# Six of sixteen recurrence units finish with the Newton step done ahead of the numerator, one unit later

**Trace summary.** How to read it: one execution, slowest core, us unless ns; L and a number is a source line. 1 busy time by engine, 2 the same in 40 slices (tenths; PEclk the granted TensorE clock), 3 DMA queues, 4 the chain that set the end, 5 groups by cost and what they waited for, 6 DMA issues and landing times.

```text
span 642.0 us, 6218 instructions
## 1 busy us (share of the span) xinstructions
PE 557.3 (87%) x2030; PEld 375.3 (58%) x2030; DVE 517.5 (81%) x601; ACT 396.7 (62%) x485; POOL 304.1 (47%) x209
## 2 busy tenths in 40 slices
PE   4888998941598988988599998959999998999998
PEld 2343434311465555555488886647788766788886
DVE  6999999889999999989796799798989988311112
ACT  6567557969988988595576675376586547111110
POOL 5895786443333333330386685665888464000000
PEclk9998998975798998999699999998999999999999
DMA  8000000020000000000401100242220011500001
GB/s 273 33 2 1 31 34 2 0 78 13 13 13 12 13 12 22 3 17 17 148 27 72 49 18 17 66 131 83 82 66 18 17 66 54 176 1 1 0 1 65
DMA packets 16384, 28.04 MB, mean 44 GB/s; under 512 B 2464, under 2 KB 4000, under 8 KB 16352
## 3 DMA queue, kind: packets, MB, share of 16 engines
q1 hardware_dynamic: 16352, 27.65, 13.0%
HBM read 19.25 MB, written 8.39 MB: 43 GB/s over the span
## 4 chain that ended last, share of the span: by engine, by line
PE 28%; DVE 24%; issue 14%; POOL 7%; ACT 4%; DVEq 0%; ACTq 0%; POOLq 0%
PE ps_u L1173 10%; PE ps_d L1214 9%; DVE ring L1410 9%; PE ps_g L1173 9%; DVE ring L1446 3%; POOL packed L1092 2%; DVE s_rounds L1300 2%; POOL packed L1096 1%; POOL km_rounds L1080 1%; ACT ring L706 1%; DVE s_rounds L1291 1%; DVE packed L687 1%; DVE ps_u L1282 1%; ACT L910 1%; DVE act_h L1422 1%
## 5 line engine op out<-in xcount | busy, mean ns | idle before, releaser
L706 ACT ACTIVATE ring<-packed,lut_in,lut_d 128x1536 f32<-128x1536 uint8 (+1 forms) x104 | 144.2, 1460 | 21.3 <-DVE ring L1410 21.3
L1173 PE MATMUL ps_g<-xh,wh 128*128 128x512 f32 x144 | 62.0, 430 | 47.3 <-POOL wl L1129 38.4
L1410 DVE COPY_PREDICATED ring<-ps_b,ring 128x3072 f32<-128x3072 uint8 (+1 forms) x26 | 79.3, 3097 | 0.8 <-PEq L223 0.8
L1282 DVE TENSOR_TENSOR ps_u<-act_h,ps_u 128x512 f32<-128x512 f32 x35 | 24.2, 690 | 68.8 <-PE ps_u L1173 68.6
L949 ACT ACTIVATE hh<-ps_u 128x512 fp32r<-128x512 f32 x35 | 20.9, 598 | 83.0 <-DVE ps_u L1282 83.0
L1173 PEld LDWEIGHTS ps_g<-xh,wh 128*128 128x128 f32 x144 | 28.9, 201 | 62.8 <-POOL wl L1129 45.1
L910 ACT ACT_TABLE_LOAD x48 | 61.6, 1283 | 0.9
L1173 PE MATMUL ps_g<-xh,wl 128*128 128x512 f32 x144 | 59.9, 416 | 0.0
L1173 PE MATMUL ps_g<-xl,wh 128*128 128x512 f32 x144 | 59.9, 416 | 0.0
L1173 PE MATMUL ps_u<-xh,wh 128*128 128x512 f32 x144 | 57.9, 402 | 1.2 <-DVE hl L1287 1.2
L1173 PE MATMUL ps_u<-xh,wl 128*128 128x512 f32 x144 | 57.1, 397 | 0.0
(11 more groups left out here) (239 smaller groups left out, 1412.8 us busy)
## 6 DMA issues: line engine op xcount, KB each, us to landing
kb_rounds<-in_k SPq DMA_DIRECT2D x16, 256.0 KB, 2.6
packed<-in_idx SPq DMA_DIRECT2D x11, 192.0 KB, 2.3
kb_first<-in_k SPq DMA_DIRECT2D x8, 256.0 KB, 4.4
xb_first<-in_x SPq DMA_DIRECT2D x8, 256.0 KB, 4.9
base_rounds<-in_x SPq DMA_DIRECT2D x8, 256.0 KB, 3.1
xs_rounds<-x_scratch SPq DMA_DIRECT2D x8, 256.0 KB, 2.9
y<-xs_rounds SPq DMA_DIRECT2D x8, 256.0 KB, 2.1
xs_rounds<-in_x SPq DMA_DIRECT2D x8, 256.0 KB, 2.9
```

What stands on the lines that cost most here:

```text
L706: return nc.scalar.activation(dst, bit0, ACT.Identity, bias=v["lut_in"][:, 2 * n:2 * n + 1], scale=v["lut_d"][:, n:n + 1])
L1173: ins = nc.tensor.matmul(out, w[at][:, a], m[:, c, :], start=c == 0 and n == 0, stop=c == CC - 1 and n == 2)
L1282: V.tensor_tensor(ps_u[:, :], act_h, ps_u[:, :], ALU.mult).then_inc(S["h_full"], 1)
L1410: V.copy_predicated(even, mask[:, None, :].to_broadcast([P, 2, mask.shape[1]]), odd).then_inc(pairs_done, 1)
```

**Starting point.**

| what | value |
|---|---|
| median of 3 runs | 643.95 us |
| profiled execution | 643.83 us, span 642.0 us, mean granted clock 0.952 |
| PE / DVE busy over the span | 557.3 us (87%) / 517.5 us (81%) |
| ACT / POOL busy over the span | 396.7 us (62%) / 304.1 us (47%) |
| DVE / ACT / POOL busy in 30 to 48 us | 16.82 / 10.99 / 17.50 of 18 us |
| in 48 to 64 us | 15.12 / 11.56 / 8.71 of 16 us |
| in 64 to 96 us | 31.72 / 17.02 / 25.20 of 32 us |
| in 96 to 128 us | 29.48 / 28.02 / 16.69 of 32 us |
| in 128 to 140 us | 8.46 / 8.79 / 7.52 of 12 us |

**Computes.**

```python
def recurrence(r, k, v, w, u, time_emb):           # v is k here
    tf = sigmoid(sum(time_emb, -1))
    decay = exp(-exp(w)) * (0.5 + 0.5 * tf)
    ek = exp(minimum(k, 30)); ekv = ek * v
    nf, df = scan(ekv, ek, decay)                  # forward:  a = a * decay + x_t
    nb, db = scan_reversed(ekv, ek, decay)
    euk = exp(minimum(u + k, 30))
    num = nf + nb - ekv + euk * v
    den = df + db - ek + euk
    return sigmoid(r) * (num / maximum(den, 1e-8)) * (0.8 + 0.2 * tf)

h = recurrence(x, k, k, w0, u0, cond)              # layer 0
s = softmax(h @ router_w.T + router_b); tw, ti = top_k(s, 8)
x = x + h * sum(tw) + einsum("tk,tkh->th", tw, expert_bias[ti])
h = recurrence(x, k, k, w1, u1, cond)              # layer 1
x = x + (silu(h @ lut[gate].T) * (h @ lut[up].T)) @ lut[down].T
```

**Change tried.** For units 4, 5, 6, 7, 12 and 13 (all of layer 1) ScalarE forms den x rec - 2 with an Identity that adds a constant, POOL multiplies the reciprocal by it, and VectorE's finish is one operation instead of two. ScalarE's part stands before the denominator of the next unit, POOL's after `cap`, `lift` and `gate_base0` of the next turn. VectorE's finish of such a unit moves from the end of turn u+1 to turn u+2, between its denominator scans and its numerator scans.

```diff
+    EARLY = [4, 5, 6, 7, 12, 13]
 # ScalarE
+            def rest_of(u):
+                q = u % NQ
+                act.wait_ge(S["newton"], u + 1)
+                nc.scalar.activation(dr[q][:, :], dr[q][:, :], ACT.Identity, bias=v["least"][:, 2:3]).then_inc(S["rest_ready"], 1)
...
+                if u - 1 in EARLY:
+                    rest_of(u - 1)
                 act.wait_ge(S["den_sum"], u + 1)
                 if u >= NQ:
                     act.wait_ge(S["newton"], u - NQ + 1)
-                    act.wait_ge(S["quotient"], u - NQ + 1)
+                    act.wait_ge(S["ratio_done"], u - NQ + 1)
 # POOL
+            def refined(u):
+                q = u % NQ
+                pool.wait_ge(S["rest_ready"], EARLY.index(u) + 1)
+                nc.gpsimd.tensor_tensor(rec[q][:, :], rec[q][:, :], dr[q][:, :], ALU.mult).then_inc(S["refined"], 1)
...
                 if u >= 1:
                     gate_base0(u - 1)
+                if u - 1 in EARLY:
+                    refined(u - 1)
                 lower(u)
 # VectorE, finish(u)
                 dve.wait_ge(S["num_sum"], u + 1)
+                if u in EARLY:
+                    dve.wait_ge(S["refined"], EARLY.index(u) + 1)
+                    V.scalar_tensor_tensor(out=base1_of[r][:, c, :], in0=ps_num[u % 2][:, :], scalar=osc2[:, r:r + 1],
+                                           in1=rec[q][:, :], op0=ALU.mult, op1=ALU.mult).then_inc(S["ratio_done"], 1)
+                    return
 # VectorE, turn u
                 scan_pair(ek[c], fd[q], bd[q], d, S["den_scans"])
+                if u - 2 in EARLY:
+                    finish(u - 2)
...
                 scan_pair(ekv[c], fn[q], bn[q], d, S["num_scans"])
...
-                if u >= 1:
+                if u >= 1 and u - 1 not in EARLY:
                     finish(u - 1)
```

More of the change, by code:

```diff
@@ L70, in build @@
         osc2 = sb("osc2", [P, B])
-        least = sb("least", [P, 2])
+        least = sb("least", [P, 3])
         packed = sb("packed", [P, 7 * WJ], U8)
@@ L110, in build @@
             e_ready e_capped t0_ready den_scans den_part num_scans num_half den_sum num_sum den_ready den_full lifted num_full ln_done
-            recip_done newton quotient ratio_done base0_ready logits_done l0_chain top_done exps_done picked picked_hi
+            recip_done newton rest_ready refined quotient ratio_done base0_ready logits_done l0_chain top_done exps_done picked picked_hi
             picked_lo pick_done spread_done mix_done mix_half mixed x1_ready t1_ready base1_ready x_hi x_lo gate_done up_done
@@ L332, in _ @@
             constants_act(nc, v, act)
-            act.wait_ge(v["pool_consts"], 5)
+            act.wait_ge(v["pool_consts"], 6)
             ek_of(0, 0)
@@ L573, in finish @@
                                        in1=rec[q][:, :], op0=ALU.mult, op1=ALU.mult).then_inc(S["quotient"], 1)
-                dve.wait_ge(S["quotient"], u + 1)
+                dve.wait_ge(S["quotient"], u + 1 - sum(n < u for n in EARLY))
                 dve.wait_ge(S["newton"], u + 1)
@@ L1554, in constants_pool @@
     nc.gpsimd.memset(v["least"][:, 1:2], DEN_MIN).then_inc(pool_consts, 1)
-    pool.wait_ge(pool_consts, 4)
+    nc.gpsimd.memset(v["least"][:, 2:3], -2.0).then_inc(pool_consts, 1)
+    pool.wait_ge(pool_consts, 5)
     nc.gpsimd.affine_select(out=ident[:, :], in_=ident[:, :], compare_op=ALU.not_equal, fill=1.0, base=0,
@@ L1561, in constants_pe @@
     pe.wait_ge(v["consts_in"], 48)
-    pe.wait_ge(v["pool_consts"], 5)
+    pe.wait_ge(v["pool_consts"], 6)
     nc.tensor.matmul(v["ps_a"][:, 0:B], v["ones"][:, :], v["cond_t"][:, :], start=True,
```

**Predicted.** The prediction took VectorE to bound the first stage up to 126 us, its last turns hanging on ScalarE; +2.4 to 3 us by turn 9 and ScalarE's 0.6 end it some 3 us later: 643.95 + 3.1 = 647.0 us, range 644.8 to 648.8.

**After the run.** New time over old: 1.0041, so close to no change.

The kernel after takes 647.46 us (median of 7 runs, 646.60 to 647.76) beside 643.96 us before (7 runs, 643.33 to 646.18): ratio 1.0041, 95% interval 1.0028 to 1.0054, so 3.5 us slower. The profiled execution took 647.76 us.

The account below looks back on a forecast made before the run.

Parts of the forecast that it names:

- The stall in turn 6: VectorE, between turn 6's scan pairs, waits 2.9 us for POOL's product of unit 4, expected at about 48.5 us.
- The router's exps behind it: In turn 6 VectorE's cap, ScalarE's router exps and VectorE's reciprocal come late, so turn 7 starts 1.9 us late.
- Turns 7 and 8: VectorE gains nothing over both turns, since the split of the router's picked weights waits for ScalarE.
- Turn 9: VectorE gets one added finish of 0.65 us; delay then +2.4 us, perhaps 3 with a POOL wait at unit 7.
- The end of the stage: First stage's last turns: savings of units 12 and 13 only lengthen VectorE's wait; ScalarE's chain grows about 0.6 us.
- Passed on by the next stage: The VectorE-bound second stage passes on the first stage's delay of some 3 us: 647.0 us.
- The rival: Set up for the experiments: each of six converted units costs about a sixth of the 3.5 us; no chance given.
- The other rival: Without the turn 6 stall, VectorE's savings reach the end: 641.6 us predicted, about 641 in experiments; chance of faster 0.10.

**Why the kernel became slower, and where the prediction held.**

The change makes the kernel 3.5 us slower. Main cause: the Newton step of unit 4, moved to ScalarE and POOL, is wanted by VectorE between the scan pairs of turn 6, and POOL, without a gap there, comes to it only after two operations for the next unit (`cap`, 1.48 us, and `lift`, 1.27 us). VectorE stood idle for 2.94 us, once, and everything that hangs on turn 6 followed. With unit 4 alone converted the kernel took 646.42 us against 644.16 before (1.2 to 3.5 us slower), with the other five 645.74 (1.0 to 2.3 us slower). Converting those five has a cost of its own: VectorE's filled gaps became waits, POOL's added products met operations of VectorE, and ScalarE's added operation for unit 13 stands in the last, ScalarE-bound turns.

The stall is not the only bound on turn 6. With VectorE's finish moved behind the cap the stall was gone, and turn 7 still began 1.52 us later than before, instead of 2.69. Of that, 0.51 us stands at VectorE's reciprocal, which then waited 3.14 us for ScalarE, whose chain had one more operation (0.73 us) and no gap. The other 1.01 us are the two router multiplies behind it (1.11 and 1.37 us instead of 1.04 and 0.42), beside POOL's `lift` and its new product for unit 5. With unit 4 left as it was and the other five converted, that longer multiply alone made turn 7 0.99 us late.

The ledger by the starts of VectorE's turns, before against after:

| stretch | difference |
|---|---|
| turn 5: two operations and a wait for POOL gone | -1.69 us |
| turn 6: stall +2.94, wait for the router's exps +1.38 (2.02 for 0.64), the router's two multiplies +0.49, one finish operation instead of two -0.80, small differences +0.37 | +4.38 us |
| turn 7 (6.77 to 7.30): one finish operation less, a new wait of 1.18 us for ScalarE | +0.53 us |
| turn 8 (7.48 to 7.66): one finish operation less, the key cap 0.91 us longer | +0.18 us |
| turn 9 (8.42 to 9.46): an added finish and 0.48 us of waiting for POOL | +1.04 us |
| turns 10 to 12 | 0.00 us |
| turn 13 to the eviction of unit 13's denominator, ScalarE's read of it from PSUM (6.67 to 5.25): TensorE's granted clock 1.00 instead of 0.55 | -1.42 us |
| from there to the first select (31.00 to 31.62): ScalarE's operation for unit 13 | +0.62 us |
| sum | +3.64 us |

Point by point:

- **The stall in turn 6.** Forecast 2.9 us, measured 2.94. Putting POOL's product directly behind POOL's den x rec cut it to 0.88 us, and moving VectorE's finish of the unit behind the cap removed it; so its cause, the order on POOL against the place on VectorE, is shown.
- **The router's exps behind it.** The forecast had VectorE's cap of the next key (its minimum with 30) 1.9 us late, the exps of the router and VectorE's reciprocal hanging on it, and turn 7 late by the same. Measured: cap and reciprocal 2.2 and turn 7 2.69 us late. The chain was right, and 0.49 us was missing behind the reciprocal: the two router multiplies took 0.42 and 1.53 us instead of 1.04 and 0.42. Before, the first had met POOL's `lift`; after, the second started at 57.24, and POOL's new product for unit 5 ran from 57.23 to 58.49. With unit 4 alone converted, and so without that product, they took 0.43 and 0.42 us.
- **Turns 7 and 8.** Forecast: together they gain nothing, as the split of the router's picked weights waits for ScalarE where a finish had stood. Measured: the wait came (1.18 us), and together they lost 0.71 us. The key cap of turn 8 took 1.30 us instead of 0.39 beside a POOL multiply:

```profile
70.64 1.50 POOL L430 TENSOR_TENSOR ekv_first<-ek_first,kb_first 128x512 f32<-128x512 f32 x1
71.12 1.30 DVE L573 TENSOR_SCALAR ek_first<-kb_first 128x512 f32<-128x512 f32 x1
```

- **Turn 9.** Forecast 0.65, perhaps with a wait for POOL; measured 1.04 with a wait of 0.48 us. So at turn 10 VectorE was 4.44 us late where the forecast had 2.4 to 3 (its own terms, 1.9 and 0.65, make 2.55): this is the term that was mis-sized.
- **The end of the stage.** Forecast: the savings of units 12 and 13 only lengthen a wait, and ScalarE's chain grows by 0.6 us. Measured: ScalarE's operation for unit 13 cost 0.62 us, and the last wait was 4.04 us instead of 3.41. The one for unit 12 stood ahead of a wait of ScalarE for TensorE's sums (0.84 us) and cost nothing there. With those two units alone converted, VectorE was 2.24 us ahead at turn 14 and the kernel took 644.59 us against 644.16 (interval -0.4 to +1.2 us), no difference that can be told.
- **Passed on by the next stage.** Yes: 3.64 us at its start, 3.61 us at 306 us.

The forecast of 647.0 us thus met 647.46 partly by luck. The stall and what hangs on it were forecast rightly, but in the profiled execution two errors cancel: 1.4 to 2 us too little delay up to turn 10, and no account of 1.42 us that TensorE's clock gave back. That execution (647.76 us) was the slowest of the seven; whether the others were given the same 1.42 us is not known.

That clock also bounds what can be said. In every other trace, the kernel before included, the stretch from turn 13 to that eviction took 6.67 to 6.95 us; only the changed kernel's profiled execution has 5.25. The two variants with all six units that cut or removed the stall were 0.75 and 1.76 us ahead of the changed kernel at turn 13, yet took 648.36 and 648.31 us. In their traces the lower clock (0.62 at these sums) took back 1.70 and 1.69 us; their runs spread over 2.9 and 3.3 us, and the changed kernel was not measured beside them. So it is shown that the stall makes turn 6 late and that converting unit 4 alone costs 2.3 us; it is not shown that repairing the stall makes the six-unit kernel faster. Why the clock stayed high in the one case, after the same idle of 2.58 us, is open, as is how often it does so in other executions. It differed at another place too, without a cost that shows: from 58 to 68 us it was 0.83 before and 0.66 after, and none of VectorE's waits there ended with TensorE.

The rival, that each converted unit costs its share wherever it stands, falls with unit 4 alone (2.3 us, at least 1.2, where a sixth is 0.6) and with units 12 and 13 alone (0.4 us, no difference that can be told). That the whole cost stays the same wherever unit 4's operations stand is not excluded by the times: the two variants that cut or removed the stall took no less than the changed kernel, and only their traces tell the parts. The other rival, that VectorE's savings reach the end once the stall is gone, falls with VectorE's finish moved behind the cap: no stall, and still 648.31 us against 645.11 before. VectorE then waited 3.14 us for the router's exps. ScalarE was without a gap from 44.14 to that point, and its extra operation stood inside. A variant that removes the stall and keeps ScalarE's chain as short as before was not run.

The longer router multiplies and caps are a collision of VectorE and POOL. Where one of them met a multiply or `lift` of POOL and was the longer for it, it ended 0.27 to 0.29 us behind the POOL operation, however much of that one was left. The collision is not new with the change (1.04 us for the first router multiply before); the added POOL products make more of them and move them. It also went the other way: in the kernel before, the key cap of turn 8 kept its 0.39 us, and the POOL multiply took 1.73 us and ended 1.14 us behind it.

```profile
67.04 1.73 POOL L414 TENSOR_TENSOR ekv_first<-ek_first,kb_first 128x512 f32<-128x512 f32 x1
67.24 0.39 DVE L555 TENSOR_SCALAR ek_first<-kb_first 128x512 f32<-128x512 f32 x1
```

The Trainium skill, "SBUF — State Buffer", section "Who interferes with whom", says that VectorE, in a 2-port performance mode or with two SBUF inputs, and a GpSimd instruction that reads SBUF contend for one shared port pair, and that the pair goes to whoever issues first while the other is blocked. The traces agree in that one of the two operations is held back: 1.53 us instead of 0.42 for the multiply, 1.30 instead of 0.39 for the cap, 1.73 instead of 1.26 for POOL's multiply.

**What to carry to other kernels.**

Handing an operation of the busiest engine to two idler ones adds links to a chain. At the place where the result is wanted, read from the timeline when the helper's queue really comes to it; a share of busy time (POOL 17.50 of 18 us here) only warns. Ask also what the removed operation had been filling: VectorE's second finish stood in gaps that became waits of 2.02 and 1.18 us. And convert a unit only where the busiest engine's own order sets the end: in the last turns, bound by ScalarE, the operation added for unit 13 was paid in full (0.62 us). Removing the wait that one sees is not enough either: with the 2.94 us gone, turn 7 came only about 1 us earlier, as the next wait stood right behind.

**What the runs showed of the hardware.**

- A 128x256 multiply on VectorE with two SBUF inputs took 0.42 us alone and 1.04 to 1.53 us when it met a two-input multiply of POOL; a 128x512 cap (tensor_scalar, SBUF to SBUF) took 0.39 to 0.43 us, and up to 1.30 us when it met one. Not every meeting costs VectorE: sometimes POOL's operation is the longer one (1.73 us instead of 1.26). The finish, with one input in PSUM, kept 0.72 to 0.75 us, also beside POOL (48.62, with a POOL multiply from 48.46). An added POOL operation can thus cost VectorE time even where nobody waits for its result.
- TensorE's granted clock differed (0.55 and 1.00) between two kernels in the same three pairs of sums, behind the same 2.58 us of idle, and the first pair took 2.08 or 1.12 us. The difference was 1.42 us on the path, over a third of the 3.5 us that the change cost.
